# Fixed-key units four and five around the value product, minima before the turn, and the gate's product on GpSimd

**Profile.** The page is one execution under the profiler, slowest core; times in us unless marked ns, Lnnn a source line. Parts: engine busy times, 40 slices in busy tenths (PEclk is TensorE's granted clock), DMA queues, the critical chain, the costliest instruction groups (busy, mean ns, idle before and its releaser), DMA issues.

```text
span 818.7 us, 23041 instructions
## 1 busy us (share of the span) xinstructions
PE 785.4 (96%) x7912; PEld 717.7 (88%) x7912; DVE 697.8 (85%) x2647; ACT 525.0 (64%) x1612; POOL 467.6 (57%) x1245
## 2 busy tenths in 40 slices
PE   6999999999999899999999999999999999999978
PEld 5988999888889789898998989889898998989857
DVE  6898786888687888989888898988989889898875
ACT  4555455444555687777767777677776777777572
POOL 6823112112236596675867658686675866758553
PEclk9999999999999999999999999999999999999999
DMA  8610011000002223222222312223222222312210
GB/s 301 234 34 1 1 66 66 1 1 1 1 14 43 48 42 53 55 52 37 45 44 54 62 33 48 41 48 55 47 51 36 45 48 54 59 33 47 44 38 28
DMA packets 101333, 41.15 MB, mean 50 GB/s; under 512 B 91744, under 2 KB 98400, under 8 KB 100576
## 3 DMA queue, kind: packets, MB, share of 16 engines
q1 hardware_dynamic: 98896, 38.89, 21.3%
q10 hardware_dynamic: 2320, 0.79, 0.4%
HBM read 14.47 MB, written 4.19 MB: 23 GB/s over the span
## 4 chain that ended last, share of the span: by engine, by line
PE 84%; DVE 7%; issue 3%; POOL 2%; ACT 2%; DMA 1%; ACTq 0%; POOLq 0%; DVEq 0%
PE bank L507 58%; PE bank L713 11%; PE bank L735 8%; DVE SM L1550 2%; PE bank L706 2%; PE bank L571 1%; POOL par L1787 1%; DVE PT L1572 1%; DVE QA L1521 1%; PE bank L621 1%; PE bank L581 1%; PE bank L524 1%; ACT SM L1004 1%; PE bank L595 0%; POOL SM L1948 0%
## 5 line engine op out<-in xcount | busy, mean ns | idle before, releaser
L1948 POOL TENSOR_SCALAR SM<-SM,stb 128x32 f32<-128x32 f32 (+7 forms) x512 | 196.5, 405 | 93.2 <-DVE stb L1557 91.6
L1004 ACT ACTIVATE SM<-SM,stb 128x32 f32<-128x32 f32 (+7 forms) x512 | 206.1, 404 | 61.6 <-DVE stb L1550 58.1
L507 PE MATMUL bank<-yh,wq_lo 128*128 128x256 f32 x512 | 151.2, 295 | 0.2 <-DVE QA L1521 0.2
L507 PE MATMUL bank<-yl,wq_hi 128*128 128x256 f32 x512 | 145.1, 283 | 0.0
L507 PE MATMUL bank<-yh,wq_hi 128*128 128x256 f32 x512 | 145.1, 283 | 0.0
L713 PE MATMUL bank<-KT,QT 128*128 128x192 f32 (+4 forms) x640 | 121.0, 327 | 3.1 <-DVE stb L1550 3.1
L1550 DVE CUSTOM_DVE_ANT_0 SM<-bank,CONST 128x224 f32<-128x224 f32 (+3 forms) x320 | 97.0, 347 | 25.8 <-PE bank L713 23.2
L1572 DVE STREAM_TRANSPOSE PT<-SM 128x128 f32<-128x128 f32 (+2 forms) x232 | 99.5, 460 | 14.5 <-PE bank L735 14.5
L713 PEld LDWEIGHTS bank<-KT,QT 128*128 128x128 f32 x640 | 97.5, 190 | 6.8 <-DVE stb L1550 5.1
L507 PEld LDWEIGHTS bank<-yh,wq_lo 128*128 128x128 f32 x512 | 97.5, 190 | 1.8 <-DVE QA L1521 0.4
L507 PEld LDWEIGHTS bank<-yh,wq_hi 128*128 128x128 f32 x512 | 97.6, 191 | 0.0
(11 more groups left out here) (215 smaller groups left out, 2078.5 us busy)
## 6 DMA issues: line engine op xcount, KB each, us to landing
QT<-QA SPq DMA_DIRECT2D x248, 64.0 KB, 2.1
PT<-KV SPq DMA_DIRECT2D x256, 16.0 KB, 1.8
out<-fo SPq DMA_DIRECT2D x32, 128.0 KB, 2.0
X<-in_x SPq DMA_DIRECT2D x7, 512.0 KB, 11.0
stage<-in_wqn SPq DMA_DIRECT2D x2, 1024.0 KB, 9.5
stage<-in_wo SPq DMA_DIRECT2D x2, 1024.0 KB, 5.0
stage<-in_w1t SPq DMA_DIRECT2D x4, 256.0 KB, 5.8
stage<-in_w2t SPq DMA_DIRECT2D x2, 512.0 KB, 7.0
```

The lines of the kernel that those rows point to most:

```text
L507: i = e.matmul(dst, a, b, start=(first and j == 0), stop=(last and j == 2), skip_group_check=skip)
L1004: i = e.activation(M[:, at], M[:, at], ACT.Exp, bias=S[:, 0, j:j + 1], scale=-1.0, accum_out=S[:, 1, j:j + 1])
L1948: i = e.tensor_scalar(P[:, at], P[:, at], S[:, 2, j:j + 1], 1.0, ALU.mult, ALU.mult)
```

**Starting point.**

| | before |
|---|---|
| device time, median of three runs | 822.06 us (822.02 to 822.65) |
| the profiled execution's own time | 820.57 us |
| span of the profile | 818.7 us |
| TensorE matmul busy | 785.4 us, 96% |
| VectorE busy | 697.8 us, 85% |
| ScalarE busy | 525.0 us, 64% |
| GpSimd busy | 467.6 us, 57% |
| from 330 to 760 us: TensorE busy | 419.95 of 430 us |
| from 330 to 760 us: VectorE, GpSimd busy | 384.91 us, 301.83 us |
| TensorE before line 706 until minima of line 1550, from 270 us to the end | 15.6 us in 15 waits, the longest 3.6 us |

**Computes.**

```python
# layer 1, x is (16, 256, 256), 16 heads; xn = layernorm(x)
kv = xn @ Wkv_a;  c_kv = rmsnorm(kv[..., :64]);  k_rope = rope(kv[..., 64:])
scores = einsum('bqhd,bkhd->bhqk', q, k) / sqrt(192)      # causal mask
out = einsum('bhqk,bkhd->bqhd', softmax(scores), v) @ Wo
# the gate's mixture of eight experts, rank 16
gate = top2(softmax(xn @ router_w.T + router_b)), the two divided by their sum
mid = einsum('nd,edr->ner', xn, lora_A)
mid = mid * gate[:, :, None]                              # the product that moves
g = silu(xn @ base_w.T + base_b + 2 * einsum('ner,erd->nd', mid, lora_B))
x = x + out * g
```

**Patch.** Four edits. In the order of the units, the two T units stand fourth and fifth (counted from zero) and the M unit of the second half after them; before, that M unit was fourth and the T units fifth and sixth. The scores of the two T units are no longer issued one right behind the other, but each in its own step, so that the value product, issued at step five ahead of that step's scores, falls between the two. On VectorE, at step four of each batch, the minima of that step's unit are issued ahead of the turn of the weights that waits for the value product. The product of the middle parts with the gate, two VectorE instructions of 128x128, becomes one GpSimd instruction of 128x256, at step five on GpSimd's program.

The last batch keeps its own order of units. A semaphore "gf" is added (its list entries are left out here).

```diff
--- before.py
+++ after.py
@@ -33,8 +33,8 @@
 
 
 
-ORDER = (("W", 0, 0), ("M", 0, 1), ("M", 0, 0), ("W", 0, 1), ("M", 1, 0),
-         ("T", None, 0), ("T", None, 1), ("M", 1, 1), ("W", 1, 1), ("W", 1, 0))
+ORDER = (("W", 0, 0), ("M", 0, 1), ("M", 0, 0), ("W", 0, 1), ("T", None, 0),
+         ("T", None, 1), ("M", 1, 0), ("M", 1, 1), ("W", 1, 1), ("W", 1, 0))
 UNITS = 10
 
 HALF_DONE = [1 + max(i for i, (_, of, _) in enumerate(ORDER) if of in (None, h)) for h in range(2)]
@@ -55,6 +55,7 @@
 KV_AT, GATE_AT, SCALE_AT, NORM_AT, YN_AT = 1, 2, 6, 0, 4
 TURN_AT, TM_AT, TK_AT, LORA_AT, MISC_AT = 6, 6, 8, 8, (8, 9)
 GATE_REST = 9
+PRODUCT_AT = 5
 L0_STEPS = 70
 RING = 6
 
@@ -106,11 +107,6 @@
     else:
         at = [(6, 0), (7, 256)] if kind == "W" else [(3, 0), (4, 128), (5, 320)]
     return [(q, slice(i, i + 32 * q + 32)) for q, i in at]
-
-
-def with_next(n):
-
-    return n < TOTAL - 1 and unit(n)[1] == unit(n + 1)[1] == "T"
 
 
 def shared_bank_order():
@@ -840,10 +836,8 @@
                 if b + 1 < NB:
                     for u in Q_AT.get(m, ()):
                         l1_q(b + 1, u)
-                if n < TOTAL and not (n and with_next(n - 1)):
+                if n < TOTAL:
                     l1_s(n)
-                    if with_next(n):
-                        l1_s(n + 1)
                 if m == TK_AT and b + 1 < NB:
                     free_shared("tk", b + 1)
                     l1_tk(b + 1, jof("tk", b + 1))
@@ -1464,6 +1458,7 @@
                 j.then_inc(SEM["gt"], 1)
                 took("gt")
                 yield
+                w.wait_ge("gated", b)
                 for t in range(2):
                     j = e.tensor_scalar(ex[:, t, :, :], LR[:, t, 0:4:2, :], top[:, t, 0:1], None, ALU.subtract)
                 j.then_inc(SEM["gsub"], 1)
@@ -1479,13 +1474,7 @@
                 e.reciprocal(lv[:, 6, :], lv[:, 5, :]).then_inc(SEM["gt"], 1)
                 took("gt")
                 e.scalar_tensor_tensor(G, G, 2.0, lv[:, 6, :].unsqueeze(2).broadcast_to([128, 2, 8]), ALU.mult,
-                                       ALU.mult).then_inc(SEM["gt"], 1)
-                took("gt")
-                yield
-                for t in range(2):
-                    a = ML[:, t, 128:256].rearrange("p (x r) -> p x r", x=8)
-                    j = e.tensor_tensor(a, a, ex[:, t, 0, :].unsqueeze(2).broadcast_to([128, 8, 16]), ALU.mult)
-                j.then_inc(SEM["gated"], 1)
+                                       ALU.mult).then_inc(SEM["gf"], 1)
 
             def mids_low(b, bk):
                 w.wait_ge("tm", b + 1)
@@ -1754,7 +1743,7 @@
                     l1_kv(b + 1)
                 if 0 <= n - 2 < TOTAL:
                     inverse(n - 2)
-                if 0 <= n - LAG_T < TOTAL:
+                if 0 <= n - LAG_T < TOTAL and m != LAG_T:
                     turn_weights(n - LAG_T)
                 c, i = b, m
                 if 0 <= c < NB - 1 and i == TM_AT:
@@ -1774,6 +1763,9 @@
                     gate_sum(c + 1)
                 if n < TOTAL:
                     most(n)
+
+                if m == LAG_T and n - LAG_T < TOTAL:
+                    turn_weights(n - LAG_T)
 
         @block.gpsimd
         def _(e):
@@ -1934,6 +1926,12 @@
                     i = e.tensor_tensor(KV[b % 2][:, :, 64 + 32 * j:96 + 32 * j], kr[:, 0:2, j, :],
                                         kr[:, 2:4, 1 - j, :], ALU.add)
                 i.then_inc(SEM["kvr"], 1)
+
+            def gate_product(b):
+                a = ML[:, :, 128:256].rearrange("p t (x r) -> p t x r", x=8)
+                w.wait_ge("gf", b + 1)
+                e.tensor_tensor(a, a, ex[:, :, 0, :].unsqueeze(3).broadcast_to([128, 2, 8, 16]),
+                                ALU.mult).then_inc(SEM["gated"], 1)
 
             def queries_sum(b, g):
                 A = QA[:, :, :, :, g % 2, :]
@@ -2035,6 +2033,8 @@
                     go(factors(0), 6)
                 if g == 59:
                     key_turn(0)
+                if g == 62:
+                    gate_product(0)
             clean()
             queries_sum(0, 2)
             queries_sum(0, 3)
@@ -2044,6 +2044,8 @@
                     key_turn(b + 1)
                     chain = factors(b + 2)
                 go(chain, 3)
+                if m == PRODUCT_AT and b + 1 < NB:
+                    gate_product(b + 1)
                 for u in Q0_AT.get(n - 1, ()):
                     if u % 2 == 1:
                         queries_sum(0, u // 2)
```

More of the change, by code:

```diff
@@ L73 @@
     "zero", "w1l", "w2l", "bl", "xtl", "hsl", "bn", "ln", "xn0", "xn", "mg", "mag", "rot", "dx", "zz", "sy", "z0", "x1a", "x1b", "xo",
-    "wrl", "wnl", "wml", "lbl", "mtl", "wol", "bn1", "yn", "ytl", "kv", "kvw", "gt", "gsub", "gated", "z1", "w1",
+    "wrl", "wnl", "wml", "lbl", "mtl", "wol", "bn1", "yn", "ytl", "kv", "kvw", "gt", "gsub", "gf", "z1", "w1",
     "st", "mx", "r", "qa", "pt", "otl", "ob",
-    "clean", "par", "ang", "nu", "tab", "rt", "fill", "rl", "lr", "kr", "kvr", "n", "qq", "nw", "rs", "oc", "kwk", "kwv",
+    "gated", "clean", "par", "ang", "nu", "tab", "rt", "fill", "rl", "lr", "kr", "kvr", "n", "qq", "nw", "rs", "oc", "kwk", "kwv",
 )
```

**After the run.** Faster: a run takes 1.8% less time than it did.

| | before | after |
|---|---|---|
| device time, median | 822.34 us (4 runs, 822.02 to 822.65) | 806.99 us (4 runs, 806.87 to 809.17) |
| ratio, 95% interval | | 0.9821 (0.9807 to 0.9836) |
| the profiled execution's own time | 820.57 us | 806.87 us |
| span of the profile | 818.7 us | 805.1 us |
| one batch of layer 1, from transpose of the keys to the next | 34.93 us | 34.03 us |

What follows compares the result with a forecast made beforehand. TensorE was taken to bound layer 1, idling 0.83 us a batch; 14 x 0.83 = 11.6 us, less a little for returning waits, gave 11 us saved and 811.0 us, 8 times in 10 between 807.0 and 818.0 us.

Steps and rivals of the forecast that it cites:

- 14 batches at 0.83 us each, 11.6 us: Layer 1, TensorE's idle time ahead of the second T unit's scores: removed in 14 batches, 0.83 us each, 11.6 us.
- The first batch gains little: First batch of layer 1: gains little from the change; no size given, and it is outside the 14 batches counted.
- A little (0.6 us) taken off for waits that come back where banks are given back: Where banks are given back, waits may reappear; a little is taken off the 11.6 us, leaving 11 us.
- Nothing is added to TensorE's work: TensorE in layer 1: the change adds no work there; no time was set aside for it.
- The T unit's turn and minima take some 2 us and fit into 1.97 us: VectorE ahead of the weights' turn: some 2 us of work fits the removed product's 1.22 us plus 0.75 us idle.
- The unit issued behind the value product needs only the minima of two units earlier: TensorE behind the value product: in the new order the second T unit's scores can follow at once.
- The product on GpSimd fits: GpSimd before the middle parts' transpose: about 0.76 us fits its 3.33 us idle, though the transpose comes some 0.8 us sooner.
- The strongest way to a slower kernel: Middle parts' transpose or its bank about 1.1 us late: 14 x (1.1 - 0.83) = 4 us lost, 826 us; slower 0.06.

**Why the prediction was right, and where its sizes were off.**

**The main cause.** TensorE stood idle once in each batch because VectorE, in its fixed program order, stood in a turn that waits for the value product and had the minima behind it that TensorE needed next. Issuing those minima ahead of the turn ends that. With this edit alone the kernel took 807.28 us, against 821.77 us of the kernel before beside it and 806.99 us for the whole change; with everything but this edit it took 823.52 us. A batch went from 34.93 to 33.89 us with it alone, and to 34.03 us with the whole change. In the table the fourteen batches are those behind the first one, from the profiled execution; the kernel before had a median of 822.34 us beside the whole change and 821.77 us beside the others.

| parts of the change in the kernel | us a batch | us for fourteen batches | median, us |
|---|---|---|---|
| none | 34.93 | 489.81 | 822.34 |
| minima ahead of the turn | 33.89 | 474.69 | 807.28 |
| order and split | 35.09 | 492.25 | 826.38 |
| product on GpSimd | 34.92 | 489.65 | 819.05 |
| minima, product | 33.91 | 474.85 | 803.94 |
| minima, order | 34.56 | 484.33 | 817.34 |
| order, product | 35.09 | 492.34 | 823.52 |
| all three | 34.03 | 477.37 | 806.99 |

**The forecast was 811.0 us, between 807.0 and 818.0; measured were 806.99, which is the lower end of the range to a hundredth, and the kernel was faster, as forecast.** The mechanism was the one foretold and the idle time that it priced is the idle time that went. The sum had no term for the overlap of matmuls or for TensorE's clock, which make up most of the other 3.7 us, and one step gave credit to an edit that had earned none. That the time still met the range at its end is partly luck.

- *14 batches at 0.83 us each, 11.6 us.* The wait of 0.8 us before the second T unit's scores was what the trace names, and TensorE's idle time in the fourteen batches did fall by 11.65 us, from 12.24 to 0.59. But a batch became 34.93 - 34.03 = 0.90 us shorter and the fourteen 12.44 us; the other 0.79 us is TensorE's busy time. What the stall really cost is seen from start to end of the pair of T units: 515.09 to 517.62, or 2.53 us, before; 1.52 us when the two run on end with the minima ahead of the turn alone. That is 1.01 us, the 0.81 us of idle and 0.20 us by which the pair overlaps when nothing stands between; a batch was then 1.04 us shorter. The whole change does not get the 0.20 us, since it parts the pair again.
- *The first batch gains little.* True of its waits. The longest fell from 3.58 to 2.13 us, but another grew, and TensorE's idle time in the batch stayed as it was, 3.79 us before and 3.88 us after. The batch still took 0.96 us less, 38.12 instead of 39.08, since the clock, at a mean of 0.58 for 3.5 us behind the wait before, stayed at 1.00. The clock is also the likely reason why the medians lie 15.35 us apart and the two profiled executions only 13.70: executions of the kernel before that ran beside the other combinations took 819.98 to 820.39 us at a mean granted clock of 0.998 and 823.81 to 824.6 us at 0.992, while the whole change took 806.87 us at 0.998. At that same clock the gain is 13.1 to 13.5 us. The run with only the product moved is like it: 2.7 us less in time, with the fourteen batches unchanged.
- *A little (0.6 us) taken off for waits that come back where banks are given back.* One did, in one batch only: 0.59 us for the bank of the transpose of the middle parts, in the first batch with a value product. In the 418.00 us from 330 us on there was none.
- *Nothing is added to TensorE's work.* Nearly: the two T units took 1.52 us on end and 0.86 us each apart, and the old order with the other two parts gave 33.91 us a batch instead of 34.03. The Trainium skill, TensorEngine Tiling (Array Packing), Key Properties, says that a change of the tiling mode drains TensorE. The difference has the sign that this rule gives, but the pair also took 0.86 us each in the kernel before, where only an idle gap and no other mode stood between, so no run here shows the drain by itself.
- *The T unit's turn and minima take some 2 us and fit into 1.97 us.* They took 2.54 us (506.99 to 509.53), and the turn of the weights started about 0.5 us after the value product's end at 508.97. Two of the six minima ran beside GpSimd's two-operand instructions, at 0.40 and 0.79 us; behind the turn, with order and split alone, the same two took 0.19 and 0.22 us. So moving them brought a cost of 0.8 us that was not in the estimate. The later turn cost TensorE nothing because the chain behind has that much slack, but not enough for the product's 1.22 us more: with that put back on VectorE beside the new order the time was 817.34 us and the fourteen batches took 484.33 us.
- *The unit issued behind the value product needs only the minima of two units earlier.* True: the second T unit's scores followed the product with no wait. And not needed. The prediction treated the order as part of the cure; with order and split alone the kernel took 826.38 us, since the same VectorE delay then held up the evacuation of the latents, and TensorE waited 0.54 us for a bank instead of 0.81 us for minima.
- *The product on GpSimd fits.* It took 0.62 us and ended 1.77 us before its reader.

The strongest way to a slower kernel, a late bank for the transpose of the middle parts, was not idle talk: it is what the runs with the minima behind the turn in the new order, and with the product back on VectorE, showed, at 0.54 and 0.34 us a batch. Those are a half and a third of the 1.1 us that the prediction had assumed. The whole change stays clear of it but for the one wait of 0.59 us.

**What to carry to other kernels.**

In an engine's fixed order, look for an instruction that waits on a slow neighbour with quick, ready work behind it that the neighbour needs next: moving the quick work ahead cost nothing and was the whole gain here. A part of a change may only be there to pay for another: beside the new order the product's move saved 10.35 us, 6.96 us of it in the fourteen batches, a cost that the new order had made; beside the old order it saved nothing there (474.69 and 474.85 us), and the kernel was 3 us faster without the new order. Price a stall by the time between two like instructions of successive batches, not by the idle row alone, price the first batch by itself, and compare executions at like granted clock.

**What the runs showed of the hardware that was not expected.**

VectorE's minima of a turned T unit read two operands from SBUF. The one of 128x64 that ran while GpSimd's two-operand instruction of 128x256 was at work (508.00 to 508.73) took 0.79 us; the same form took 0.21 us at 509.13, beside GpSimd's TENSOR_SCALAR instructions, of which three took 1.40 us there and 1.15 us at 506.21 in the same batch. With no GpSimd instruction beside it the form takes 0.22 us in this trace. So beside the two-operand instruction it is VectorE that lengthens, and beside the TENSOR_SCALAR ones it is GpSimd. The Trainium skill, SBUF — State Buffer, Who interferes with whom, has it that a VectorE instruction with two SBUF inputs contends with a GpSimd instruction that reads SBUF; both pairs agree with that, and which engine pays differs. The M unit's minima, with one operand in PSUM, took 0.26 to 0.35 us in the same place of the run with the old order put back.

TensorE's clock moved the time by microseconds between kernels with like waits. In the first batch it fell to its lower level around waits of 3.58 us (kernel before) and 2.97 us (minima ahead of the turn, alone), and with a wait of 2.13 us (the whole change) it did not. But with a wait of 1.97 us (minima ahead and product moved) it fell, to a mean of 0.53 from 276 to 278 us, and with one of 2.57 us (product moved, alone) it stayed at 1.00, so the length of the wait alone does not decide it. The executions with the minima alone moved ahead went from 805.22 us at a mean granted clock of 0.996 to 809.15 us at 0.989. Differences of 1 to 4 us between two of these kernels are therefore partly clock, and the period of a batch, measured at full clock, tells them apart better.
